# Graph layer, state-space scan and mixture of experts on eight cores: both input-term products on VectorE, and the branch on left-over decays turned round

### Which function is being tuned?

```python
# L=2048 rows, D=256, DI=512 channels, NS=16 states, NE=8 experts
x = x + relu(a_norm @ layernorm(x) @ W.T + b)            # a_norm: normalised adjacency, 2048 x 2048
h = rmsnorm(layernorm(x), w_rms1)
xs, res = split(h @ W_in)
xs = silu(causal_conv(xs, 4 taps) + conv_b)
dt, Bm, Cm = split(xs @ W_x)
delta = softplus(dt @ W_dt + b_dt); A = -exp(A_log)
dBu = delta * xs * Bm                                    # the input term, per state n
dA_cs = exp(reverse cumulative sum of delta * A)
y = sum_n(cumsum(dBu * dA_cs) / (dA_cs + 1e-12) * Cm) + xs * Dp
x1 = (y * silu(res)) @ W_out + layernorm(x)
g = softmax(rmsnorm(x1) @ W_gate)
out = x + x1 + sum_e g_e * (silu(rmsnorm(x1) @ W1_e + b1_e) @ W2_e + b2_e)
```

### What was edited?

GpSimd's two products per block move to VectorE: `make_du(b - 1)` right after `make_delta(b - 1)`, `make_bu0` right before its scan (block 4's ahead of the convolution of block 6). The test for left-over decays is worked out ahead of the scan of block 6, the flag is read ahead of the scan of the own block, and the branch is turned: the common case is now the `If` body, with its own copy of the rest of the program, and the general one the `Else`. In the common copy the products with the carries, which are zero, are left out. ScalarE starts on the experts' weights at `scanned_own` instead of `gen_over`. The low parts of W1 of experts 0 and 1 go from GpSimd to VectorE, those of their W2 the other way.

```diff
 (gpsimd)
-            def make_du(b):
-                pool.wait_ge(delta_made, CI * (b + 1))
-                pool.wait_ge(u_made, CI * (b + 1))
-                pool.tensor_tensor(du(b), delta(b), u_buf[:, b % 2], ALU.mult).then_inc(du_made, 1)
-            def make_bu0(b):
...
-                if b >= 2:
-                    make_du(b - 2)
-                    make_bu0(b - 2)
...
-            make_du(OWN - 1)
-            make_bu0(OWN - 1)
-            make_du(OWN)
...
-            for e in range(2):
-                lower_w1(e)
...
+            pool.wait_ge(x_low, 1)
+            for e in range(2):
+                pool.wait_ge(w2_high, e + 1)
+                pool.tensor_tensor(weights_low(e)[:, W1S:W1S + W2S], weights(e)[:, W1S:W1S + W2S],
+                                   weights_high(e)[:, W1S:W1S + W2S], ALU.subtract).then_inc(w2_low, 1)
 (scalar)
-            with act.If(any_left != 0):
+            with act.If(any_left == 0):
+                act.wait_ge(scanned_own, 1)
+                experts()
+            with act.Else():
...
 (vector)
+            def make_du(b):
+                dve.wait_ge(delta_made, CI * (b + 1))
+                dve.tensor_tensor(du(b), delta(b), u_buf[:, b % 2], ALU.mult).then_inc(du_made, 1)
+            def make_bu0(b):
+                dve.wait_ge(b0_kept, b + 1)
+                dve.wait_ge(du_made, b + 1)
+                dve.tensor_tensor(bu0, du(b), b0.unsqueeze(1).broadcast_to([P, CI, BL]), ALU.mult)\
+                    .then_inc(bu0_made, 1)
...
             def first_state(b):
+                if b < OWN and b != OWN - 3:
+                    make_bu0(b)
                 dve.wait_ge(bu0_made, b + 1)
...
                     graph_rows(b + 2)
                     norms(b + 2)
+                    make_bu0(b - 2)
                 conv(b)
...
                 if b:
                     make_delta(b - 1)
+                    make_du(b - 1)
...
             make_delta(OWN)
+            make_du(OWN)
...
+            me.wait(decays_at)
+            me.did(dve.tensor_reduce(worst[:, :], decays[:, :, :].rearrange("p m n -> p (m n)"),
+                                     AX, ALU.max))
+            me.wait()
+            dve.tensor_scalar(worst[:, :], worst[:, :], -1e30, None, ALU.max).then_inc(worst_made, 1)
             first_state(OWN - 1)
...
+            (worst1 and flag made, then bu0 of the own block)
+            dve.wait_ge(flag_made, 1)
+            any_left = dve.value_load(flag[0:1, 0:1])
+            first_state(OWN)
+            scan_end = me.n
+            me.wait(scan_end)
+            dve.nop().then_inc(scanned_own, 1)
...
-            dve.wait_ge(flag_made, 1)
-            any_left = dve.value_load(flag[0:1, 0:1])
-            with dve.If(any_left != 0):
+            def late_rows_and_experts(general):
+                dve.nop().then_inc(yg_made, 1)
+                dve.wait_ge(al_exp, 1)
+                dve.wait_ge(bul_made, 2)
+                if general:
+                    (first1, first, and their two additions to bul1 and bul)
+                me.did(dve.memset(al1[:, :, 0], 0.0))
...
+            with dve.If(any_left == 0):
+                late_rows_and_experts(False)
+            me.n = at_branch
+            with dve.Else():
...
+                me.wait()
+                dve.nop().then_inc(gen_over, 1)
+                late_rows_and_experts(True)
```

More of the change, by code:

```diff
@@ L380, in build_program @@
         gen_over = sem("gen_over")
+        scanned_own = sem("scanned_own")
         yg_made = sem("yg_made")
@@ L543, in _ @@
             for b in range(NB):
-                if b >= 2:
-                    make_du(b - 2)
-                    make_bu0(b - 2)
                 if b + 2 < len(UNITS):
                     root_of_unit(b + 2)
-            make_du(OWN - 1)
-            make_bu0(OWN - 1)
-            make_du(OWN)
             pool.wait_ge(gnn_done, NT)
+            pool.wait_ge(delta_made, CI * NB)
             pool.tensor_tensor(al1, a_late1, late1(delta(OWN)), ALU.mult).then_inc(al_made, 1)
@@ L1118, in _ @@
             act.activation(tl_flat, tl_flat, ACT.Copy, bias=1.0).then_inc(tl_tanh, 1)
-            act.wait_ge(flag_made, 1)
-            any_left = act.value_load(flag[0:1, 0:1])
-            with act.If(any_left != 0):
[L1124 to L1141, removed]
             def place_w1(e):
@@ L1167, in hidden @@
                                    ACT.Copy).then_inc(h_high_made, 1)
[L1169 to L1188, removed]
+            def experts():
+                act.wait_ge(bul_made, 2)
+                place_w1(0)
+                place_w1(1)
+                place_w2(0)
+                place_w2(1)
+                for e in range(2, 4):
+                    place_w1(e)
+                    place_w2(e)
+                act.wait_ge(xm_turned, 1)
+                act.activation(xmT[:, 0, :], ps[:, 1, 0:BL], ACT.Copy, scale=vcol(V_W2)).then_inc(xmT_kept, 1)
+                act.wait_ge(xmT_kept, CD)
+                act.activation(xm_high, xmT, ACT.Copy).then_inc(x_high, 1)
+                act.wait_ge(logit_made, 1)
+                act.activation(gw[:, :, :], gw[:, :, :], ACT.Exp).then_inc(gexp_made, 1)
+                for e in range(NE):
+                    hidden(e)
+                    if e + 4 < NE:
+                        place_w1(e + 4)
+                        place_w2(e + 4)
@@ new lines, in _ @@
+            act.wait_ge(flag_made, 1)
+            any_left = act.value_load(flag[0:1, 0:1])
+            with act.If(any_left == 0):
+                act.wait_ge(scanned_own, 1)
+                experts()
+            with act.Else():
+                act.wait_ge(bc_saved, 16 * NB)
+                for i, (n, b) in enumerate(GEN):
+                    if i:
+                        act.wait_ge(gen_used, i)
+                    act.dma_start(gbc, bc_rows.rearrange("(a n) l -> n a l", a=2)
+                                  [n, :, b * BL:(b + 1) * BL].partition_broadcast(P))\
+                        .then_inc(gen_loaded, 16)
+                    for m in range(CI):
+                        act.activation(ga[:, m, :], delta(b)[:, m, :], ACT.Exp,
+                                       scale=amat[:, m, n:n + 1]).then_inc(gen_a, 1)
+                    if b == OWN:
+                        for m in range(CI):
+                            act.activation(gth[:, m, :], rsum[:, m, :], ACT.Tanh,
+                                           scale=ahalf_neg(ahalf, m, n), bias=tanh_bias[:, :])\
+                                .then_inc(gen_a, 1)
+                act.wait_ge(gen_over, 1)
+                experts()
@@ L1395, in _ @@
                 rsum[:, :, BL - LATE - 1:BL - LATE].broadcast_to([P, CI, NL]), ALU.mult))
-            first_state(OWN - 1)
[L1397 to L1407, removed]
+            me.wait(decays_at)
[3 more added lines that the diff above has]
+            dve.tensor_scalar(worst[:, :], worst[:, :], -1e30, None, ALU.max).then_inc(worst_made, 1)
+            first_state(OWN - 1)
             dve.wait_ge(worst_turned, 1)
@@ L1412, in _ @@
             dve.tensor_scalar(flag[:, :], worst1[:, :], limit, None, ALU.is_gt).then_inc(flag_made, 1)
+            dve.wait_ge(du_made, NB)
+            dve.wait_ge(b0_kept, NB)
+            dve.tensor_tensor(bu0, du(OWN), b0.unsqueeze(1).broadcast_to([P, CI, BL]), ALU.mult)\
+                .then_inc(bu0_made, 1)
+            dve.wait_ge(flag_made, 1)
[4 more added lines that the diff above has]
+            dve.nop().then_inc(scanned_own, 1)
             dve.wait_ge(th0_made, CI)
@@ L1421, in _, with lower_w2, lower_hidden, mix @@
             me.wait()
-            dve.wait_ge(flag_made, 1)
-            any_left = dve.value_load(flag[0:1, 0:1])
-            with dve.If(any_left != 0):
+            def late_rows_and_experts(general):
[3 more added lines that the diff above has]
+                if general:
+                    me.did(dve.tensor_tensor(first1[:, :], al1[:, :, 0], carry[:, :, 1], ALU.mult))
+                    me.did(dve.tensor_tensor(first[:, :, :], al[:, :, :, 0],
+                                             carry[:, :, 2:NS].rearrange("p m n -> p n m"), ALU.mult))
+                    me.wait()
+                    me.did(dve.tensor_tensor(bul1[:, :, 0], bul1[:, :, 0], first1[:, :], ALU.add))
+                    me.did(dve.tensor_tensor(bul[:, :, :, 0], bul[:, :, :, 0], first[:, :, :], ALU.add))
+                me.did(dve.memset(al1[:, :, 0], 0.0))
+                me.did(dve.memset(al[:, :, :, 0], 0.0))
+                me.wait()
+                me.did(dve.tensor_tensor_scan(al_flat, al_flat, bul_flat, 0.0, ALU.mult, ALU.add))
+                me.wait()
+                dve.wait_ge(tc_made, 2)
+                me.did(dve.tensor_tensor(al_flat, al_flat, tl_flat, ALU.mult))
+                me.wait()
+                me.did(dve.tensor_reduce(ysum[:, :, :], al.rearrange("p n m t -> p m t n"), AX, ALU.add))
+                me.wait()
```

(149 more changed lines are left out.)

### What did one profiled run look like?

The page is one execution under the profiler, slowest core; times in us unless marked ns, Lnnn a source line. Parts: engine busy times, 40 slices in busy tenths (PEclk is TensorE's granted clock), DMA queues, the critical chain, the costliest instruction groups (busy, mean ns, idle before and its releaser), DMA issues.

```text
span 372.3 us, 5420 instructions; the slowest of 8 cores (368.8 to 372.3 us)
## 1 busy us (share of the span) xinstructions
PE 295.3 (79%) x1504; PEld 254.2 (68%) x1504; DVE 253.2 (68%) x504; ACT 187.3 (50%) x345; POOL 128.5 (35%) x159
## 2 busy tenths in 40 slices
PE   0298998899998999988879982944404989899995
PEld 0287886688987888876767771832203877789995
DVE  1688988603464647797979797497799296377663
ACT  0575221120162578476585835759951261587541
POOL 1575577660101041323315141130587053354000
PEclk9999898989999999999999996775555999899998
DMA  7999999503003030303002030120000000000000
GB/s 182 259 324 342 334 342 320 212 0 114 0 2 117 0 116 4 116 2 105 12 16 103 1 118 0 28 90 4 1 0 3 4 1 0 3 2 0 2 3 29
DMA packets 6914, 30.78 MB, mean 83 GB/s; under 512 B 856, under 2 KB 1632, under 8 KB 4704
## 3 DMA queue, kind: packets, MB, share of 16 engines
q1 hardware_dynamic: 6448, 29.90, 24.1%
q10 hardware_dynamic: 432, 0.49, 0.8%
HBM read 29.86 MB, written 0.52 MB: 82 GB/s over the span
## 4 chain that ended last, share of the span: by engine, by line
PE 35%; DVE 28%; issue 13%; DMA 9%; ACT 6%; SPq 5%; POOL 3%; DVEq 1%; ACTq 0%; POOLq 0%
PE ps L647 14%; PE ps L64 13%; DMA arena<-adj_t 9%; DVE shared L1313 8%; DVE shared L1295 4%; SPq L441 2%; DVE arena L1280 2%; PE ps L736 2%; SPq L440 2%; POOL qr L525 2%; DVE xrow L1385 1%; PE ps L779 1%; DVE dt_parts L1335 1%; PE ps L640 1%; DVE shared L1228 1%
## 5 line engine op out<-in xcount | busy, mean ns | idle before, releaser
L647 PE MATMUL ps<-zw,arena 128*128 128x256 f32 x512 | 121.6, 391 | 0.0
L647 PEld LDWEIGHTS ps<-zw,arena 128*128 128x128 f32 x512 | 98.5, 196 | 14.9 <-issue 1.7
L1295 DVE SCALAR_TENSOR_TENSOR shared<-shared,vec 128x256 f32<-128x256 f32 x96 | 38.8, 479 | 14.6 <-ACT shared L1067 14.5
L525 POOL TENSOR_TENSOR qr<-q,mhalf 128x4 f32<-128x4 f32 (+1 forms) x9 | 8.4, 938 | 84.8 <-DVE q L1258 84.8
L530 POOL TENSOR_TENSOR arena<-arena,shared 128x1024 f32<-128x1024 f32 x8 | 20.1, 2508 | 47.3 <-DVE arena L1280 47.3
L1228 DVE TENSOR_REDUCE shared<-arena 128x256 f32<-128x2048 f32 x8 | 29.8, 3722 | 4.6 <-DMA arena<-adj_t 4.6
L1313 DVE TENSOR_TENSOR_SCAN shared<-shared,carry 128x256 f32<-128x256 f32 x28 | 32.8, 1231 | 0.0
L589 POOL TENSOR_TENSOR arena_parts<-arena,arena_parts 128x1024 fp32r<-128x1024 f32 x8 | 19.5, 2448 | 26.4 <-ACT arena_parts L1147 26.4
L64 PE MATMUL ps<-shared_parts,arena_parts 128*128 128x256 f32 x192 | 25.7, 294 | 1.8 <-DVE shared_parts L1519 1.8
L64 PEld LDWEIGHTS ps<-shared_parts,arena_parts 128*128 128x128 f32 x192 | 25.0, 203 | 1.9 <-issue 1.9
L736 PE MATMUL ps<-shared,win 128*128 128x256 f32 x112 | 25.3, 379 | 0.0
(11 more groups left out here) (186 smaller groups left out, 526.9 us busy)
## 6 DMA issues: line engine op xcount, KB each, us to landing
arena<-adj_t SPq DMA_DIRECT2D x16, 1024.0 KB, 31.4
arena<-w SPq DMA_DIRECT2D x16, 512.0 KB, 4.2
xrow<-x SPq DMA_DIRECT2D x4, 512.0 KB, 10.6
win<-w_in SPq DMA_DIRECT2D x1, 1024.0 KB, 32.3
wout<-w_out SPq DMA_DIRECT2D x1, 512.0 KB, 27.8
shared<-gnn_wt ACTq DMA_DIRECT2D x1, 256.0 KB, 6.8
wx<-w_x SPq DMA_DIRECT2D x1, 256.0 KB, 30.6
shared<-w_dt SPq DMA_DIRECT2D x1, 256.0 KB, 28.9
```

The costliest lines, as they stand in the source:

```text
L525: pool.tensor_tensor(qr[:, 0:n], q[:, 0:n], mhalf[:, 0:n], ALU.pow).then_inc(rooted, 1)
L647: ins = pe.matmul(ps[:, GNN_BANK[k], i * D:(i + 1) * D], arena[t // TB][:, j, (t % TB) * P:(t % TB + 1) * P], zw[:, j, :], start=start, st ...
L1295: ins = dve.scalar_tensor_tensor(u, stage[:, i, j:j + BL], vcol(V_CW + TAPS * i + j), u, ALU.mult, ALU.add)
```

### How fast was the old version?

| | before |
|---|---|
| median of 3 executions | 374.0 us (372.72 to 422.87) |
| profiled execution, its own time | 373.84 us |
| its span, slowest core (all cores) | 372.3 us (368.8 to 372.3) |
| PE busy | 295.3 us (79%) |
| DVE busy | 253.2 us (68%) |
| ACT busy | 187.3 us (50%) |
| POOL busy | 128.5 us (35%) |
| chain of waits, by engine | PE 35%, DVE 28%, issue 13%, DMA 9%, ACT 6% |
| chain, by line | L647 14%, L64 13%, DMA of adj_t 9%, L1313 8%, L1295 4% |

### Did it help?

The kernel now needs 2.4% more time.

The changed kernel takes 382.66 us, median of four executions (381.67 to 383.12), against 373.82 us before: ratio 1.0243, 95% interval 1.0209 to 1.0277, slower. The same kernel in a later set of rounds gave 1.0248 (1.0218 to 1.0278). Spans of the profiled executions: 372.3 us before, 381.0 us after, 8.7 us more. In some executions the cores of one die run over 1% longer at a lower granted clock; every ratio here leaves these out.

What follows compares the result with a forecast made beforehand. VectorE was taken to bound the block loop and the stretch after the last scan. 3 + 1.5 + 1 - 10 = -4.5 us took 374.0 to 369.5 us, range 363.5 to 374.5.

Steps and rivals of the forecast that it cites:

- Five blocks of this kind cost 3 us: Loop over the blocks: delta to carry takes 5.3 us instead of 4.7, 0.6 us more a block, 3 us for five.
- a product of 1024 columns: Loop, VectorE: each such product takes 1.23 us, counted twice per block from delta to carry.
- the scans, 4.72 us beside GpSimd: Loop, VectorE: a block's four scans fall from 4.72 to 2.67 us once GpSimd no longer multiplies beside them.
- the faster split of the 32 rows of dt: Loop: it gets back 2.1 us, worth little, as ScalarE makes decays (1.71 us) before the convolution's input.
- 10 of 11.5 us at the branch and the carries: After the last scan: 6.67 us ahead of the next operation plus 4.9 us of zero-carry products; 1.5 us stays.
- what was added ahead: Ahead of the branch: 1.5 us for block 6's product before its scan, 1 us for the early flag read.
- the read of the flag: Ahead of the last scan: reading the flag there adds 1 us.
- all of the gain: At the branch: the 10 us saved all lie on the path to the output projection and the unchanged experts.
- The way to the other side: Branch still stalls 6.67 us, only 4.9 us of carries won, blocks cost 1.5 us each: 379 us; no separate chance.

### Why the prediction of 369.5 us was wrong

**Main cause of the outcome.** The loop over the blocks grew by 16.5 us, from 107.4 to 123.9 us, because the product `bu0`, made by VectorE right before the scan that reads it, now frees the single buffer of the row b0 late. ScalarE's copy of the next b0 waits 4.2 us for it, the turn of the next rows on TensorE 4.3 us behind that copy, and the in-projection and the next convolution follow. A second b0 buffer, with the products left on VectorE, brought the loop back to 107.9 us and the kernel to 0.976 of before; making the same product ahead of the convolution, with one buffer, gave passes of 19.9 to 20.1 us and, in one execution, 0.967. These two runs show the cause.

**The step that failed** is "Five blocks of this kind cost 3 us", 0.6 us each, the price of two products on VectorE less what the scans win back. The terms were right as far as they went: a product of 1024 columns took 1.23 us as forecast, the scans fell from 4.72 to 2.68 us, and with the wait for b0 out of the way a pass was 0.7 us longer. But the sum followed only the chain that starts at the data: step sizes, product, scan, carry, ScalarE, convolution. The product has a second effect, on the buffer that it reads. In place of 3 us the loop paid 16.5: four passes cost 4.0, 3.6, 3.5 and 6.1 us, and the fifth gave 0.7 back. In the trace before, it could be seen: GpSimd ended the product 11.6 us before ScalarE copied the next row, and the sum has no term for that distance.

**The clock made it dearer.** TensorE, which waits 4.3 us in each of the first three passes, was granted 0.86 of full speed on average over such a pass, 1.00 before: in the second of them 0.50 (1.2 GHz) for the 4.7 us behind the wait, and 1.00 (2.4 GHz) ahead of it. The turn and the ten graph products behind the wait took 5.3 us instead of 2.8. With two b0 buffers TensorE waited 2.6 us at this place in the second pass, with the product made earlier 2.4 us, and that pass stood at 1.00 again; the third stood at 0.92 and 0.91 and was no longer, so in those kernels a slower stretch fell into slack. No run separates wait and clock. An estimate from these rows: the turn and the ten products are on the path to the next convolution, so 2.5 of the 3.6 us by which this pass grew are the clock's, and the wait itself has the rest. Both were gone in the kernels without the wait for `bu0`.

**The contention was read rightly.** It was forecast that the scans, 4.72 us beside GpSimd, would take 2.67 without it, and that the faster split of the 32 rows of dt would be worth little. Both came out: the scans took 2.68 us, and the split fell from 2.53 to 0.41 us while the pass with two b0 buffers was still 0.7 us longer. The Trainium skill, "SBUF — State Buffer", section "SBUF: two separate sides", says that VectorE and GpSimd have a pair of ports in common that one of them holds for a whole instruction, also against a VectorE operation with two SBUF inputs. The traces agree: an operation of 32 rows took 2.53 us beside a GpSimd product of 2.36 us and 0.41 us alone.

**The branch was right, and a little small.** It was forecast that 10 of 11.5 us at the branch and the carries would go; 11.1 went (idle 6.67 to 0.46 us, carries 4.86 to 0). Less what was added ahead, forecast at 2.5 us with block 6's product and measured at 1.3 us from the own step sizes to the last product, the stretch is 9.7 us shorter, 7.5 forecast. With the products left on GpSimd the rest of the change came to 0.975 of before. The price of the carries wasn't their own, though: with GpSimd quiet the same four operations took 0.7 us. What ended the idle time isn't separated: the branch was turned and the read of the flag moved ahead of the last scan in one step. At its new place the read held VectorE for no more than 0.17 us, where 1 us was forecast.

**A term was missing at the end.** The forecast let all of the gain pass to the output projection. TensorE's queue holds twelve filler products, whose result nobody reads, between the two halves of that projection; they are there to keep its clock up. Before, TensorE was through with them and waited 1.0 us more for the late rows; now the second half starts 4.1 us after these are ready, and 3.9 of the 9.7 us were lost there. Without those fillers 3.7 us passed from the late rows to the first operation behind the projection, instead of 6.1, and 2.2 before. So they account for 2.4 of the 3.9 us; the rest stays, as the last eight products then took 3.44 us instead of 1.89 at a lower clock. That kernel took 386.7 us, in one execution, where the kernel before took 383.8.

**The way to the other side** was named, 379 us, with blocks at 1.5 us each and a branch that still stalls. The blocks cost more than that, for a reason that it didn't name, and the branch didn't stall. 369.5 plus the 13.5 us by which the loop was short (16.5 against 3) and 3.9 us for the fillers, less 2.2 us for the larger gain at the branch (9.7 against 7.5), makes 384.7; the three stretches that no term spoke of gave -1.8, +0.8 and -1.0 us, which leaves 382.7, against 382.66 measured. The six stretches are the whole span, so this sum had to come near; it says where the time went and not why.

**What stays open.** On a slower chip, where the kernel before took 383.8 us, the kernel with two b0 buffers and the one with the products on GpSimd came out about half a per cent better (0.976 and 0.975) than the stretches of the traces before and after the change add up to (0.981 for both); there is no trace of the kernel before from that chip, so it isn't known where. Nor is it known why the idle time at the old branch was 6.67 us in the kernel before and 4.10 with the products alone on VectorE. In the kernel before, ScalarE went on at 295.22, 4.1 us after the last product (291.12), and VectorE 2.6 us later; so it is these 2.6 us that are unexplained.

### What carries over to other kernels?

When an operation moves to another engine or to a later place in its queue, list not only who reads its result but who waits for it to let go of its inputs; with a single buffer the second list can set the pace, as it did here. Put such an operation at the place in the queue where the engine waits anyway: 1.2 us of work put into a wait of VectorE cost nothing and took the kernel from 1.024 to 0.967 of before (one execution, on the slower chip). And when rows come earlier than before, look in the consumer's queue for filler that was sized for the old time.

### What did the runs show of the hardware?

- With the branch's common case as the body that follows, and the flag read ahead of the last scan, VectorE was idle for 0.46 us around it; with the common case behind a long body, and the flag read right at the branch, for 6.67 and 4.10 us in two kernels. Which of the two did it wasn't tried.
- Four operations of at most 56 columns took 4.9 us beside two GpSimd products of 2.4 us each, and 0.7 us without them: the rows of 2.33 and 2.15 us for 4 columns weren't these operations' own price.
- In passes of 24 us in which TensorE stood idle for 4.3 us, its granted clock was 0.50 behind the idle time and 0.86 over the pass; in passes in which it stood for 2.4 to 2.7 us at the same place the clock over the pass was 1.00 twice and 0.91 and 0.92 once each.
- Two chips ran the same kernel before in 375.05 and 383.81 us; on the slower one the granted clock in the experts was 0.75 to 0.80 in the kernel with two b0 buffers, against 0.95 to 0.97 in the trace of the kernel before, an execution of 373.8 us. So times are compared as ratios to the kernel before on the same chip, and even these may be off by half a per cent from chip to chip.
